# A mixture-of-experts stage that sends each token only to the two experts it picked, through a scatter to device memory

**Profile.** One profiled execution on the slowest core, in us unless ns is written; L12 is line 12 of the kernel. 1 busy time (PEld: TensorE's weight loads), 2 busy tenths in 40 slices (PEclk: granted clock), 3 DMA queues, 4 the chain that ended last, 5 costly groups with the idle time before them and its releaser, 6 DMA issues. The chain is left out here.

```text
span 1246.2 us, 37568 instructions
## 1 busy us (share of the span) xinstructions
PE 1083.9 (87%) x12736; PEld 779.0 (63%) x12799; DVE 986.4 (79%) x2441; ACT 698.1 (56%) x1452; POOL 635.1 (51%) x1111
## 2 busy tenths in 40 slices
PE   3579999999999996938888888888885999999998
PEld 3558787787878775625555555555553566666665
DVE  7968888889888885747888878888883777777775
ACT  5446776767677673524454444445442665656664
POOL 3615554545455554353555555555564555555554
PEclk8779999999999998868888988899896999999999
DMA  9120000000000000000000000000000000000000
GB/s 255 25 75 7 8 4 6 5 4 6 4 6 4 6 1 2 1 4 8 6 6 4 6 4 6 4 6 6 4 1 1 2 10 11 9 8 8 8 9 9
DMA packets 26146, 17.53 MB, mean 14 GB/s; under 512 B 6966, under 2 KB 22636, under 8 KB 26092
## 3 DMA queue, kind: packets, MB, share of 16 engines
q1 hardware_dynamic: 24476, 15.57, 4.7%
q10 hardware_dynamic: 1616, 1.25, 0.3%
HBM read 14.71 MB, written 2.10 MB: 13 GB/s over the span
## 5 line engine op out<-in xcount | busy, mean ns | idle before, releaser
L625 POOL TENSOR_TENSOR prob_lo<-prob,prob_hi 128x512 f16<-128x512 f32 x128 | 148.4, 1159 | 190.8 <-ACT prob_hi L663 190.8
L1300 POOL TENSOR_TENSOR pr_lo<-pr,pr_hi 128x512 f16<-128x512 f32 x128 | 149.1, 1166 | 162.0 <-ACT pr_hi L1345 155.0
L1725 POOL TENSOR_TENSOR g_s<-g,g_s 128x512 f16<-128x512 f32 x128 | 145.7, 1159 | 141.4 <-ACT g_s L1758 141.4
L1344 ACT ACTIVATE pr<-bank 128x512 f32<-128x512 f32 x128 | 76.3, 596 | 174.8 <-PE bank L1567 169.0
L1857 DVE SCALAR_TENSOR_TENSOR g<-bank,cols,silu 128x512 f32<-128x512 f32 x128 | 94.0, 748 | 42.9 <-ACT silu L1751 21.0
L662 ACT ACTIVATE prob<-bank 128x512 f32<-128x512 f32 x128 | 76.3, 596 | 81.2 <-PE bank L898 66.2
L1751 ACT ACTIVATE silu<-bank,cols 128x512 f32<-128x512 f32 x128 | 86.9, 684 | 59.8 <-PE bank L118 58.9
L116 PE MATMUL bank<-xcT,qk 128*128 128x128 f16 x512 | 95.6, 224 | 8.7 <-DVE v_s L746 7.6
L1758 ACT ACTIVATE g_s<-g 128x512 f16<-128x512 f32 x128 | 79.8, 628 | 32.9 <-DVE g L1857 21.1
L116 PE MATMUL bank<-zT,up 128*128 128x512 f16 x256 | 98.2, 383 | 0.0
L118 PE MATMUL bank<-zT,up 128*128 128x512 f16 x256 | 98.0, 383 | 0.0
(11 more groups left out here) (303 smaller groups left out, 4026.9 us busy)
## 6 DMA issues: line engine op xcount, KB each, us to landing
ctx_in<-ctx SPq DMA_DIRECT2D x32, 64.0 KB, 1.8
ctx<-ctx SPq DMA_DIRECT2D x32, 64.0 KB, 1.8
x_out<-acc SPq DMA_DIRECT2D x8, 256.0 KB, 2.3
w_s<-L_ffn_W SPq DMA_DIRECT2D x1, 1024.0 KB, 10.2
wq_s<-L_xattn_w_q SPq DMA_DIRECT2D x1, 512.0 KB, 4.0
wk_s<-L_xattn_w_k SPq DMA_DIRECT2D x1, 512.0 KB, 5.2
wv_s<-L_xattn_w_v ACTq DMA_DIRECT2D x1, 512.0 KB, 6.8
wo_s<-L_xattn_w_o ACTq DMA_DIRECT2D x1, 512.0 KB, 7.9
```

The lines of the kernel that those rows point to most:

```text
L625: pool.tensor_tensor(prob_lo[:, par, :], prob[:, par, :], prob_hi[:, par, :], ALU.subtract).then_inc(problo_done, 1)
L1300: pool.tensor_tensor(pr_lo[:, par, :], pr[:, par, :], pr_hi[:, par, :], ALU.subtract).then_inc(c_lo, 1)
L1725: pool.tensor_tensor(g_s[:, e % 2, c, 1, :], g32[:, c, :], g_s[:, e % 2, c, 0, :], ALU.subtract).then_inc(g_lo, 1)
```

**Timings so far.**

| | before |
|---|---|
| time, median of 3 | 1248.26 us |
| span of the profiled execution | 1246.2 us |
| TensorE matmul busy | 1083.9 us (87%) |
| VectorE busy | 986.4 us (79%) |
| ScalarE busy | 698.1 us (56%) |
| GpSimd busy | 635.1 us (51%) |
| moved from and to device memory | 14.71 MB read, 2.10 MB written |
| store of one set, 256 KB (`x_out<-acc`), issue to landing | 2.3 us |
| load of 1024 KB of weights (`w_s<-L_ffn_W`), issue to landing | 10.2 us |

**Task.**

```python
x = x + jnp.tanh(g_xattn[0]) * _L0_xattn_ref(_layernorm(x), ctx, ctx, ...)   # 16 heads of 64
x = x + jnp.tanh(g_ffn[0])   * _L0_ffn_ref(_layernorm(x), ...)
x = x + jnp.tanh(g_xattn[1]) * _L1_xattn_ref(_layernorm(x), ctx, ctx, ...)   # 16 heads of 8
x = x + jnp.tanh(g_ffn[1])   * _L1_ffn_ref(_layernorm(x), ...)               # the experts:

scores = softmax(xf @ Wg.T)                                # E = 8 experts, xf: 4096 x 128
expert_weights, expert_indices = jax.lax.top_k(scores, 2)
expert_weights = expert_weights / expert_weights.sum(-1, keepdims=True)
gates = (one_hot(expert_indices, E) * expert_weights[..., None]).sum(axis=1)
g = silu(_lora_in(xf, W1, b1, A1, B1)) * _lora_in(xf, W3, b3, A3, B3)        # t, e, 256
y_e = _lora_out(g, W2, b2, A2, B2)                                            # t, e, 128
y = jnp.einsum('te,ted->td', gates, y_e)
```

**Patch.** The stage of the experts is written anew in three phases. First, all 8 sets are routed: VectorE normalizes, finds the two experts of each token and their gates, and TensorE counts with matmuls against a triangle of ones how many tokens ahead of each one picked the same expert. From that comes a row number in `dispatched`, a table in device memory with a region of 4096 rows for each expert, and GpSimd scatters each token's row (128 values, its return address, its gate; 520 bytes) twice, with 64 indirect DMAs of 128 rows. Second, a table of 72 blocks of 128 rows is worked out from the counts (expert of each block, and first row). Each block is loaded, turned, projected up and down with weights chosen by a register that every engine loads from the table, and scaled by the gate; GpSimd scatters the result to `returned`. A block's rows that no token fills have a return address out of bounds, and are dropped; during attention of layer 0, 15 DMAs write that filling to all of `dispatched`. Third, `returned` (4 MB) is loaded back, added to the tokens and stored. The routing product is now one float32 matmul, and the bias of the down-projection is a seventh matmul.

```diff
+CAP = 4096
+BLK = 128
+NB = 2 * CAP // BLK + E
+ROW = P + 2
+FILLS = 15
+FILL = -(-(E * CAP + NB * BLK) // (P * FILLS))
+ROWS = P * FILLS * FILL
+DROP = 1 << 20
...
+        dispatched = nc.dram_tensor("dispatched", [ROWS, ROW], F32)
+        returned = nc.dram_tensor("returned", [2 * CAP, P], F32)
...
+            blank_rows = a_sb("blank_rows", [P, FILL, ROW])
...
+                sp.wait_ge(blanks_ready, 2)
                 with sp.Fori(0, B // 2 - 1) as i:
                     load(2 * i + 2, 0)
                     load(2 * i + 3, 1)
+                    sp.dma_start(dispatched[bass.ds(i * (P * FILL), P * FILL), :].rearrange("(p r) c -> p r c", p=P),
+                                 blank_rows[:, :, :]).then_inc(filled_rows, 16)
...
+                pool.memset(blank_rows[:, :, 0:P], 0.0).then_inc(blanks_ready, 1)
+                pool.memset(blank_rows[:, :, P:ROW].bitcast(I32), DROP).then_inc(blanks_ready, 1)
...
+            TURNR, LOGB, RANKB, COUNTB = bank[0:2], bank[2:4], bank[4:6], bank[6]
+            TURNB, H1B, H3B, YB = bank[0:2], bank[2:4], bank[4:6], bank[6:8]
...
+                    sp.wait_ge(table_ready, 1)
+                    for j in range(NB):
+                        row = sp.value_load(table[0:1, 1, j:j + 1], min_val=0, max_val=ROWS - BLK)
+                        if j >= 4:
+                            sp.wait_ge(y_sent[j % 4], 16 * KB * (j // 4))
+                        sp.dma_start(zb[:, j % 4, :, :],
+                                     dispatched[bass.ds(row, BLK), :].rearrange("(t p) c -> p t c", p=P))\
+                          .then_inc(b_loaded[j % 4], 16)
+                    for i in range(4):
+                        sp.wait_ge(y_sent[i], 16 * KB * (NB // 4))
+                    for s in range(SETS):
+                        sp.dma_start(back[:, T * s:T * s + T, :, :],
+                                     returned[2 * T * P * s:2 * T * P * (s + 1), :]
+                                     .rearrange("(b p k) d -> p b k d", p=P, k=2)).then_inc(back_loaded[s // (SETS // 2)], 16)
+                    for s in range(SETS):
+                        sp.wait_ge(added, 2 * s + 2)
+                        sp.dma_start(out[T * s:T * s + T, :, :].rearrange("b s d -> s b d"),
+                                     xs[:, T * s:T * s + T, :]).then_inc(all_stored, 16)
+                    sp.wait_ge(all_stored, 16 * SETS)
...
+                    pool.wait_ge(filled_rows, 16 * FILLS)
+
+                    def copy_rows(a, par):
+                        pool.wait_ge(r_norm, a + 1)
+                        if a >= 2:
+                            pool.wait_ge(sent[par], 16 * 2 * T * (a // 2))
+                        pool.tensor_copy(zrow[:, par, :, 0, P:P + 1].bitcast(I32), home[:, T * a:T * a + T, 0:1])
+                        pool.tensor_copy(zrow[:, par, :, 1, P:P + 1].bitcast(I32), home[:, T * a:T * a + T, 1:2])
+                        pool.tensor_copy(zrow[:, par, :, 1, 0:P], zrow[:, par, :, 0, 0:P]).then_inc(r_copied, 1)
+
+                    def send_rows(a, par):
+                        pool.wait_ge(r_copied, a + 1)
+                        pool.wait_ge(routed, upto_step("gates", a + 1))
+                        pool.wait_ge(routed, upto_step("spot_at", a + 1))
+                        for t in range(T):
+                            for k in range(2):
+                                pool.indirect_dma_start(
+                                    out=dispatched[:, :],
+                                    out_offset=bass.IndirectOffsetOnAxis(ap=spot_at[:, par, t, k:k + 1], axis=0),
+                                    in_=zrow[:, par, t, k, :], in_offset=None,
+                                    bounds_check=ROWS - 1, oob_is_err=False).then_inc(sent[par], 16)
+
+                    copy_rows(0, 0)
+                    for a in range(SETS):
+                        if a + 1 < SETS:
+                            copy_rows(a + 1, (a + 1) % 2)
+                        send_rows(a, a % 2)
+
+                    for j in range(NB):
+                        pool.wait_ge(y_kept, j + 1)
+                        pool.wait_ge(b_loaded[j % 4], 16 * (j // 4 + 1))
+                        for t in range(KB):
+                            pool.indirect_dma_start(
+                                out=returned[:, :],
+                                out_offset=bass.IndirectOffsetOnAxis(ap=zb[:, j % 4, t, P:P + 1].bitcast(U32), axis=0),
+                                in_=y_s[:, j % 4, t, :], in_offset=None,
+                                bounds_check=2 * CAP - 1, oob_is_err=False).then_inc(y_sent[j % 4], 16)
...
+                    def hi_block(j):
+                        act.wait_ge(b_turn, j + 1)
+                        if j >= 2:
+                            act.wait_ge(h_done, 2 * (j - 1))
+                        act.activation(zT[:, j % 2, 0, :], TURNB[j % 2][:, 0:BLK], ACT.Copy).then_inc(b_hi, 1)
+
+                    def silu_h1(j, e):
+                        act.wait_ge(h_done, 2 * j + 1)
+                        if j >= 2:
+                            act.wait_ge(g_done, j - 1)
+                        for c in range(C):
+                            last = act.activation(silu[:, j % 2, c, :], H1B[j % 2][:, c * BLK:(c + 1) * BLK], ACT.Silu,
+                                                  bias=b1_col[:, bass.ds(C * e + c, 1)])
+                        last.then_inc(silu_done, 1)
+
+                    def hi_g(j):
+                        act.wait_ge(g_done, j + 1)
+                        if j >= 4:
+                            act.wait_ge(y_done, j - 3)
+                        act.activation(g_s[:, j % 4, :, 0, :], g32[:, j % 2, :, :], ACT.Copy).then_inc(g_hi, 1)
+
+                    def keep_y(j):
+                        act.wait_ge(y_done, j + 1)
+                        if j >= 4:
+                            act.wait_ge(y_sent[j % 4], 16 * KB * (j // 4))
+                        for t in range(KB):
+                            last = act.activation(y_s[:, j % 4, t, :], YB[j % 2][:, t * P:(t + 1) * P], ACT.Copy,
+                                                  scale=zb[:, j % 4, t, P + 1:P + 2])
+                        last.then_inc(y_kept, 1)
+
+                    act.wait_ge(table_ready, 1)
+                    hi_block(0)
+                    for j in range(NB):
+                        e = act.value_load(table[0:1, 0, j:j + 1], min_val=0, max_val=E - 1)
+                        if j + 1 < NB:
+                            hi_block(j + 1)
+                        silu_h1(j, e)
+                        hi_g(j)
+                        if j >= 2:
+                            keep_y(j - 2)
+                    keep_y(NB - 2)
+                    keep_y(NB - 1)
...
++                    def pick(a, par):
...
+                        dve.tensor_tensor(taken[:, :, :], picked[:, :, 0, :], picked[:, :, 1, :], ALU.add).then_inc(routed, 1)
+                    def carry(a, par):
...
+                        dve.tensor_reduce(taken_sum[:, :], taken[:, :, :].rearrange("p t e -> p e t"), AX.X, ALU.add)\
+                           .then_inc(routed, 1)
...
+                        dve.tensor_tensor(before[:, 1 - par, :], taken_sum[:, :], before[:, par, :], ALU.add)\
+                           .then_inc(routed, 1)
...
+                    def spots(a, par):
+                        dve.wait_ge(r_rank, a + 1)
+                        if a > 0:
+                            dve.wait_ge(routed, upto_step("pplace", a))
+                        dve.tensor_tensor(place[:, :, :], RANKB[par][:, 0:T * E].rearrange("p (t e) -> p t e", e=E),
+                                          region[:, :, :], ALU.add).then_inc(routed, 1)
+                        dve.wait_ge(routed, upto_step("place", a + 1))
+                        if a > 0:
+                            dve.wait_ge(routed, upto_step("spot", a))
+                        dve.tensor_tensor(picked_place[:, :, :, :], picked[:, :, :, :],
+                                          place[:, :, :].unsqueeze(2).broadcast_to([P, T, 2, E]), ALU.mult)\
+                           .then_inc(routed, 1)
+                        dve.wait_ge(routed, upto_step("pplace", a + 1))
+                        if a > 0:
+                            dve.wait_ge(routed, upto_step("spot_at", a))
+                        dve.tensor_reduce(spot[:, :, :], picked_place[:, :, :, :], AX.X, ALU.add).then_inc(routed, 1)
+                        dve.wait_ge(routed, upto_step("spot", a + 1))
+                        if a >= 2:
+                            dve.wait_ge(sent[par], 16 * 2 * T * (a // 2))
+                        dve.tensor_copy(spot_at[:, par, :, :], spot[:, :, :]).then_inc(routed, 1)
+
+                    dve.wait_ge(r_const, 9)
+                    normalize(0, 0)
+                    normalize(1, 1)
+                    for a in range(SETS):
+                        rank(a, a % 2)
+                        pick(a, a % 2)
+                        carry(a, a % 2)
```

(195 more changed lines are left out.)

363 lines of the change are left out of this document (165 added, 198 removed).

**Forecast.** It took TensorE as the old bound, with fixed costs and handovers replacing matmul columns. Routing 100, blocks 230, tail 33 and blank rows 3 made 366 us against 292.5 us, so 1322 us, range 1235 to 1425 us.

**After the run.** Change in run time: +38.2%.

The changed kernel takes 1725.34 us (median of 4 runs, 1723.44 to 1727.09) against 1248.72 us for the kernel before on the same chip: a ratio of 1.382, with a 95% interval of 1.380 to 1.384. It is 477 us slower. The profiled execution spans 1721.7 us.

The account below looks back on a forecast made before the run.

Parts of the forecast that it names:

- The sum: Expert stage: 100 + 230 + 33 + 3 = 366 us against 292.5 us before, 74 us more, giving 1322 us.
- A block: Expert phase: ScalarE and VectorE work in series plus register loading, 3.2 us each, 230 us for 72.
- the pieces of ScalarE and VectorE: Within each block: 128x128 operations at 278 ns on ScalarE and 344 ns on VectorE.
- The series of ScalarE and VectorE: Within each block: five ScalarE pieces and a wait for two products, about 2.3 us with handovers.
- Routing and the table: Before the blocks: GpSimd takes 11 to 12 us a set; with start and table, about 100 us.
- The scatter: Routing on GpSimd: eight a set, estimated at 1.2 us each because no row prices one.
- The load of the expert's register: Before each block: 0.5 to 1 us more, not priced by any row.
- Matmul columns stop being the limit: Expert projections: 3.6 times fewer rows, so fixed costs and handovers set the limit in place of columns.
- The tail: After the blocks: 25 us to load 4 MB, 8 us for last adds and store, 33 us together.
- The blank rows: Filling unfilled rows of the dispatch table: adds 3 us.
- The strongest way to the other side: Expert stage: 0.9 us scatters, hidden register loads, 2.3 us a block, 30 us tail; about 1222 us; chance of faster 0.17.

**Why the prediction was wrong.**

The sum had forecast 1322 us, 74 us over the kernel before; the kernel takes 1725.34 us, 477 us over it. The direction was right, the size was not, and the time lies far above the range of 1235 to 1425 us.

**The main cause of the measured outcome is a ring of four slots that closes through device memory.** Each block waits for the result of an earlier one to be scattered and to land, for the slot that this frees to be loaded, and for the engines' work in between: one round of 8.2 us a block in series, 72 times. It is shown by the slots alone. With four slots the kernel takes 1725 us and a block 8.19 us; with five, 1440.89 us and 4.19 us; with eight, 1326.28 us and 2.58 us. So 399 of the 477 us are this wait. Another 46 us are the same kind of wait in the routing, and with both gone the kernel takes 1280.42 us, still 33 us over the kernel before.

Step by step:

- *A block was put at 3.2 us, 230 us for all 72, by adding up the pieces of ScalarE and VectorE.* This is the step that failed; the blocks took 597.5 us. The pieces were sized well for the most part (277 ns for a copy on ScalarE and 347 ns on VectorE, for 278 and 344 in the sum; silu took 363), and with the wait removed a block takes 2.58 us, less than the sum had it. What was left out is that a slot is not free when its block has been computed but when its scatter has landed, 2.2 us after the scatter begins, and must then be loaded, 1.8 us more. The depth of the ring (4) less the blocks that the order of the streams holds in it (3: one taken in ahead, two waiting for the down-projection) leaves one block a round. The diff has both numbers; they were not set against each other. The series of ScalarE and VectorE that the sum took for the limit of a block, 2.3 us, is one only in the kernel that has eight slots and no registers, where it closes in 2.09 us; with eight slots and registers the limit is TensorE's own stream.
- *Routing and the table were put at 100 us.* They took 147.0 us. The scatter was sized well: 0.97 us of GpSimd and 0.30 us between two of them, 1.27 us for 1.2 in the sum. But the sum let GpSimd's scatters run over VectorE's chain, and they did not. Two slots for a set made the normalization of the set after next wait for all eight landings, and it stands ahead of the next set's ranking in VectorE's order: 18.7 us a set. With four slots for routed sets a set took 10.9 us, the time fell by 45.9 us, and routing and the table took 102 us, as the sum had it. It is the same error as with the blocks.
- *The load of the expert's register was put at 0.5 to 1 us a block.* In the changed kernel it is not to be seen, hidden in the wait. With eight slots it shows as a gap of 0.54 us on TensorE, and with constants for the expert, which leave out the choice by the table, the kernel was 39.0 us shorter: 0.53 us a block at an equal granted clock of 1.00 (2.62 against 2.09 us). The term was sized well, at the low end, and lay off the path in the changed kernel. What it did not say is on which engine: TensorE's own stream was 1.27 us a block shorter without registers, and the gain is smaller because ScalarE and VectorE end last then.
- *Matmul columns stop being the limit.* Right: TensorE is busy for 30 us of 100 where it had been for 98.81 us. But with eight slots TensorE is the limit again, busy for 40.43 us of 50, through the registers more than through columns. That the granted clock would fall to 0.50 was not said. With five slots it was still 0.57 (from 1200 to 1300 us) while a block had halved to 4.19 us, and it rose to 0.86 with eight, so the low clock did not make the 8.19 us a block; it went with the waits.
- *The tail was put at 33 us and took 23.4 us.* Loading the 4 MB was priced by a transfer among others; half of them had landed 9.4 us after the first issue, when the adds began. *The blank rows were put at 3 us.* The stages ahead end 0.5 us later in this trace and 0.4 to 2.5 us later in the traces of the four kernels made from it, which is no more than the 2.6 us between the fastest and the slowest of seven runs of the kernel before: no run shows a cost of their own.
- *The strongest way to the other side* was a scatter of 0.9 us and hidden register loads, for 1222 us (without the blank rows' 3 us). It took the ring to be deep enough as well. Even with both rings deep enough the kernel takes 1280.42 us, 1.027 of the kernel before. Its stage is then about 90 us of routing up to the first load of a block (965.9 to 1055.5 us) with 12 us ahead of it, 199 us of blocks and 24 us of tail, where 292.9 us had done the whole with routing hidden behind the experts. A factor of 3.6 fewer rows is spent on small pieces with fixed costs, and on phases that do not overlap here. Whether that kernel without registers would be faster than the kernel before was not tried; taking the 39.0 us off 1280.42 us gives 1241 us, an estimate within 1% of it.

The Trainium skill, "DMA: Bandwidth & Descriptors", "Anatomy of one DMA — SWDGE (gpsimd) path", gives about 2.0 us plus bytes over 436 GB/s for a DMA issued from GpSimd, which makes an estimate of 2.15 us for a scatter of 64 KB. The trace agrees with medians of 2.2 and 2.3 us from issue to landing.

**What to carry to other kernels.**

For every ring of buffers, write down who frees a slot and in which step of whose stream, and count: slots, less the steps by which the streams run ahead or behind, are the blocks that share one round. The round's latency over that count is a floor of the block's time (8.3 us over 1 and over 2 here), and it has to be held against the sum of the work before any sum of work is believed. Where a slot is freed by the landing of a store rather than by an engine, the round has two DMA latencies in it (2.2 and 1.8 us here), and four slots for a pipeline that holds three blocks leave a single one to hide them.

**What the runs showed of the hardware that I had not expected.**

- An indirect scatter of 128 rows, with 64 KB in all, takes GpSimd 0.97 us and follows on the last after 0.30 us; the landing comes 2.2 to 2.3 us after the issue (medians), and with four slots for routed sets eight follow each other at this pace.
- Writing 21 MB to device memory (15 x 1430 KB) beside the attention of layer 0, from 74 to 437 us, left the end of that work 0.4 to 2.5 us later than in the kernel before, over five traces.
- With a block loaded and one scattered every 2.58 us (51 GB/s, eight slots), the scatters landed in 2.2 us and the loads in 1.8 us, as they did at one every 8.19 us.
- Taking the expert of a block from a register costs TensorE about 1.3 us a block at the full clock (2.62 us of its stream, against 1.35 us of work with constants): 0.55 us of gap ahead of the block, and matmuls that start later at the head of a product. ScalarE's and VectorE's registers went with it in that run.
